# Edge messages of a graph network: written once to ranked places in eight tables and summed by node afterwards, in place of being summed per tile and added into four tables

## The chip, the cores and the metric

The kernel runs on one core of a Trainium2 chip. The metric is the device time of one execution in microseconds. Times of three executions before the change are given below. One further execution was profiled, and every duration of a single instruction in this document comes from it.

## The reference

There are 6250 nodes with 48 features and 200,000 edges, sorted by `dst`. Two layers follow one another. The first one, cut to what the change touches:

```
gate = silu(edge_attr @ W1.T + b1) @ W2.T + b2          # 200000 x 48
gate = gate + sum(emb[type[src]] * (emb[type[dst]] @ adaptW.T))
msg  = gate * h[dst] * (cw * node_mult[dst])[:, None]   # cw: a cosine of edge_weight
agg  = segment_sum(msg, src)                            # by the node src
tot  = segment_sum(node_mult[dst], src)
x    = x + layernorm(h + agg / tot) * gamma + beta
```

The second layer propagates five times: `m = segment_sum(w * h[row], col)`, `h = 0.2 m + 0.8 x`, over the same edges with `w` from the degrees. The kernel does it with a dense matrix of edge counts. Nothing in it is changed.

## The kernel before

The program has four stages, with a barrier of all engines between them.

- **Setup** (L198 to L428). The edge indices are loaded so that a partition holds an edge of each tile. A tile is 125 edges, there are `T` = 1600 tiles. `lo_c` is the index (0 to 49) of the group of 125 nodes to which `src` belongs. GpSimd gathers for each node the row of its type (`image`, 50 indirect gathers at L258) and eight rows of `dst` (`found`, L266, which wait for `tile_known` from VectorE). VectorE splits the node features in three bf16 parts (L330 to L334) and SyncE writes them to DRAM as `node_parts`. ScalarE's queue clears the four tables `msg_acc` (L295).
- **Edge loop** (`layer1_windows`). A half `h` is 8 tiles, there are 200 halves (`NH`), two per round `b` of the loop, with buffers `par` = 0 and 1. SyncE loads attributes, keys and a window of `node_parts` (L633 to L647). TensorE transposes the attributes, computes the gate (`ps_mlp`, `ps_gate`), picks node types (`ps_z`) and node rows (`ps_rows`, 24 matmuls at L728) with one-hots that VectorE made (`hi_t`, `dst_t`), and counts the edges of the second layer (`ps_count`, L750) with the one-hots `code_hot` and `hi_hot`. VectorE's `same` (L918) tells which edges of a tile have the same `src`, and how many precede. `combine` (L738) sums the messages of equal `src` within a tile by 8 matmuls of f32, each of which the profile shows as two instructions; ScalarE copies the sums out (`sums`, L825). GpSimd adds each tile's rows into a DRAM table with an indirect DMA that accumulates (L665), where only the first edge of each `src` has a real row as its `target`. Tile `i` goes to table `i % 4`, and each add waits for the one before it on its table. `target` (L967) is written by VectorE once the adds of the half before last have landed.
- **Node stage** (L476 to L547). SyncE loads the row of counts and the four tables (L482), VectorE adds them up (L524), the degrees go to DRAM and back (L485, L488), and VectorE does the layer norms on 125 x 2400 elements.
- **Propagation** (L1595 and around), bound by TensorE.

The order on each engine is written by hand: the five functions `sync`, `gpsimd`, `tensor`, `scalar` and `vector`, with semaphores by name. In the queue of VectorE a half stands in this order: `same`, `junk_lo` (picks the type), one `code_hot`, `junk_z` (picks the logit from `ps_rows`), another `code_hot`, `adapt_cw`, the one-hots of the next half, `hi_hot`, seven `code_hot`, `target`, `msg`. TensorE can begin `ps_rows` of the next half only when `msg` has read the bank (`msg_ready`).

## Time and profile before

| | us |
|---|---|
| median of 3 executions | 4236.68 (4230.67 to 4237.1) |
| the profiled execution: device time | 4240.32 |
| the profiled execution: span of its instructions | 4238.4 |
| setup, to the first load of the loop | 0 to 285.4 |
| edge loop | 285.4 to 3413.7 |
| node stage | 3413.7 to 3504.9 |
| propagation | 3504.9 to 4238.4 |

The profiled execution is 3.6 us above the median. Busy shares over the span are 71% for TensorE, 59% for VectorE, 44% for ScalarE and 62% for GpSimd. They mix the four stages, which have different limits, so each stage is read on its own: first the table of stages, then within the loop the idle time of each engine and what ended it. "Issue" in a row is time in which the engine waited for nothing that the profile shows. Rows of GpSimd's indirect DMAs show the time in which GpSimd prepares the transfer, not the transfer.

### The profile page before, as it was taken

The page shows a single profiled execution, that of the slowest core. Times are in us where ns is not written, and L with a number is a line of the kernel's source. Part 1 is how long each engine was busy: PE and PEld are TensorE (multiplying, and loading weights), DVE is VectorE, ACT ScalarE, POOL GpSimd, SP SyncE. Part 2 cuts the span into 40 slices and gives each one's busy share as a digit, 9 for nine tenths or more (in the row PEclk, how much of TensorE's full clock was granted, in tenths as well). Part 3 has the DMA queues.
Part 4 walks back from the last instruction along what each step waited for, and adds up shares of the span by engine and source line. Part 5 has one row for each costly group of instructions (what it writes and reads, how often), then busy time and mean ns, then how long its engine had stood idle before and what let it go on. Part 6 is the DMA issues. An engine that isn't in the chain of part 4 may idle for free. (4 is left out here: it accounts for less than half of the span.)

```text
span 4238.4 us, 85839 instructions
## 1 busy us (share of the span) xinstructions
PE 3030.2 (71%) x18617; PEld 2264.5 (53%) x18617; DVE 2497.0 (59%) x14193; ACT 1872.7 (44%) x4874; POOL 2607.4 (62%) x1673
## 2 busy tenths in 40 slices
PE   0117777777777777777777777776777708999999
PEld 0015555556555555565555565555555505666666
DVE  1537777777777677777777777677777653111110
ACT  0006555565655655556566656565655500000000
POOL 0708888888888888888888888888878810000000
PEclk9757777777777777867777777777777658999999
DMA  4536666665666666666666666666666517676665
GB/s 43 146 93 102 94 93 94 96 96 95 96 91 94 95 94 97 96 93 95 94 97 95 96 95 96 89 95 97 96 94 94 69 54 293 247 284 250 254 260 210
DMA packets 628355, 515.46 MB, mean 122 GB/s; under 512 B 459450, under 2 KB 617747, under 8 KB 619476
## 3 DMA queue, kind: packets, MB, share of 16 engines
q1 hardware_dynamic: 330915, 420.22, 32.1%
q0 software_dynamic: 235456, 47.11, 24.7%
q10 hardware_dynamic: 61925, 47.34, 3.5%
q8 instruction: 36, 0.59, 0.1%
q14 instruction: 23, 0.19, 0.0%
HBM read 417.71 MB, written 96.70 MB: 121 GB/s over the span
## 5 line engine op out<-in xcount | busy, mean ns | idle before, releaser
L665 POOL DMA_INDIRECT msg_acc<-sums,target x1600 | 2520.9, 1576 | 598.7 <-issue 437.3
L728 PE MATMUL ps_rows<-window,dst_t 128*128 128x168 bf16 x4800 | 573.8, 300 | 478.2 <-DVE msg L973 477.3
L728 PEld LDWEIGHTS ps_rows<-window,dst_t 128*128 128x128 bf16 x4800 | 522.6, 127 | 560.7 <-issue 301.0
L1595 PE MATMUL ps_prop<-chunk,y_parts 125*96 125x504 fp8e4 (+1 forms) x3000 | 622.5, 367 | 0.0
L750 PE MATMUL ps_count<-code_hot,hi_hot 128*128 128x400 bf16 x1800 | 496.1, 392 | 172.6 <-ACT slab L831 172.6
L967 DVE TENSOR_SCALAR target<-firsts,trash 125x8 int32<-125x8 f32 x200 | 51.9, 260 | 841.9 <-DMA msg_acc<-sums,target 841.9
L738 PE MATMUL ps_sum<-msg,same 125*125 125x49 f32 x3200 | 518.7, 330 | 4.8 <-issue 4.8
L738 PEld LDWEIGHTS ps_sum<-msg,same 125*125 125x125 f32 x3200 | 511.6, 252 | 5.2 <-issue 5.2
L939 DVE TENSOR_SCALAR code_hot<-code_iota,code_in 128x400 bf16<-128x400 f16 x1800 | 502.5, 333 | 0.0
L814 ACT ACTIVATE gate<-ps_gate,adapt_cw,edge_cols 125x48 f32<-125x48 f32 x1600 | 496.8, 408 | 0.0
L1595 PEld LDWEIGHTS ps_prop<-chunk,y_parts 125*96 125x96 f16 x3000 | 361.4, 123 | 237.1
L750 PEld LDWEIGHTS ps_count<-code_hot,hi_hot 128*128 128x128 bf16 x1800 | 244.3, 150 | 401.7 <-ACT slab L831 266.9
L825 ACT ACTIVATE sums<-ps_sum 125x392 f32<-125x392 f32 x200 | 99.3, 497 | 801.8 <-PE ps_sum L738 553.9
L918 DVE SCALAR_TENSOR_TENSOR same<-src_keys,edge_cols,tri 125x125 f32<-125x125 int16 x1600 | 448.6, 345 | 0.0
L946 DVE SCALAR_TENSOR_TENSOR junk_z<-free_idx,ztype,ps_rows 125x119 bf16<-125x119 f32 x1600 | 428.1, 333 | 1.5 <-PE ps_rows L728 1.5
L842 ACT ACTIVATE off_code<-code_iota,code_in 128x400 bf16<-128x400 f16 x600 | 330.6, 617 | 128.8 <-DVE hi_in L688 128.8
L831 ACT ACTIVATE slab<-ps_count 128x400 fp8e4<-128x400 f32 x600 | 306.0, 510 | 167.4 <-PE ps_count L750 165.9
L1623 DVE TENSOR_TENSOR t<-ps_node,yn 125x192 f32<-125x192 f32 (+1 forms) x65 | 22.7, 350 | 587.0 <-PE ps_node L1573 587.0
L1607 ACT ACTIVATE sums_t<-ps_prop 96x500 f32<-96x500 f32 (+1 forms) x65 | 36.8, 566 | 697.9 <-PE ps_prop L1595 697.9
L848 ACT ACTIVATE code_hot<-off_code,ones_col 128x400 bf16<-128x400 bf16 x600 | 333.1, 617 | 23.7
L928 DVE SCALAR_TENSOR_TENSOR junk_lo<-free_idx,edge_cols,ps_z 125x50 bf16<-125x50 f32 x1600 | 315.7, 263 | 4.0 <-PE ps_z L709 4.0
L702 PE MATMUL ps_mlp<-attr_t,w_pair 80*96 80x500 f32 x400 | 278.5, 787 | 24.1 <-ACT attr_t L794 24.1
(186 smaller groups left out, 3352.2 us busy)
## 6 DMA issues: line engine op xcount, KB each, us to landing
chunk<-counts SPq DMA_DIRECT2D x55, 3150.0 KB, 10.0
dst_keys<-dst_rows SPq DMA_DIRECT2D x200, 250.0 KB
src_keys<-src_rows SPq DMA_DIRECT2D x200, 244.1 KB
hi_keys<-hi_rows SPq DMA_DIRECT2D x200, 244.1 KB
counts<-slab ACTq DMA_DIRECT2D x200, 200.0 KB
attr<-in_edge_attr_dram SPq DMA_DIRECT2D x200, 156.2 KB
msg_acc<-sums,target POOLq DMA_INDIRECT x1600
window<-node_parts SPq DMA_DIRECT2D x200, 126.0 KB
```

The source lines that it names most:

```text
L665: p.indirect_dma_start(msg_acc[k], bass.IndirectOffsetOnAxis(ap=target[:, par, i:i + 1], axis=0), sums[:, par, i, :], None, compute_op=ALU ...
L728: m = t.matmul(ps_row[:, i // RB, GW * (i % RB):GW * (i % RB + 1)], dst_t[:, par, TE * i:TE * i + P], window[:, par, k, :], start=(k == 0) ...
L738: m = t.matmul(ps_sum[0:TE, (H + 1) * i:(H + 1) * (i + 1)], same[:, par, i, :], msg[:, par, i, :], start=True, stop=True)
L750: m = t.matmul(ps_bank(k)[:, 0:GN * LO], hi_hot[:, par, :, i], code_hot[:, par, i, :], start=(i % GT == 0), stop=(i % GT == GT - 1))
L814: m = a.activation(gate[:, par, i, :], ps_gate[0:TE, H * i:H * i + H], ACT.Identity, bias=adapt_cw[:, par, i:i + 1], scale=cw_c[:, bass.ds ...
L842: m = a.activation(off_code[:, i, :], code_iota[:, :], ACT.Square, bias=code_in[:, par, HG - 1, i:i + 1], scale=-1.0)
L848: m = a.activation(code_hot[:, par, (HG - 1) * GT + i, :], off_code[:, i, :], ACT.Relu, bias=ones[:, :], scale=-1.0)
L918: m = v.scalar_tensor_tensor(same[:, par, i, :], src_keys[:, par, TE * i:TE * i + TE], src_c[:, bass.ds(h * HT + i, 1)], tri[0:TE, :], ALU ...
L928: m = v.scalar_tensor_tensor(junk_lo[:, i, :], free_idx[0:TE, 0:LO], lo_c[:, bass.ds(h * HT + i, 1)], ps_z[0:TE, LO * i:LO * i + LO], ALU. ...
L939: return v.tensor_scalar(code_hot[:, par, i, :], code_iota[:, :], code_in[:, par, i // GT, i % GT:i % GT + 1], None, ALU.is_equal)
L946: m = v.scalar_tensor_tensor(junk_z[:, i, :], free_idx[0:TE, 0:NEL], ztype[:, par, i:i + 1], ps_row[0:TE, i // RB, GW * (i % RB) + H + 1:G ...
L1595: m = t.matmul(ps[0:2 * H, n % BANKS, 0:w], y_parts[:, s % 2, j, :], source[:, :, j, :], start=(j == 0), stop=(j == LO - 1))
```

## The change

In words:

- **Tables.** There are eight tables `msg_tab` of 32,000 rows and 128 spare ones, 50 floats wide. A row range of `CAP` = 640 rows belongs to each of the 50 node groups. Tile `i` of a half writes table `i`. Every edge has a row of its own: 640 times its group, plus its rank among the edges of that group and that table so far. Row element 49 holds which node of the group it is (`hi_f`).
- **Ranks.** TensorE computes them in `rank`, three matmuls of 400 columns (the base 640 i, the running counts `cum`, and the count within the tile from the one-hots `lo_hot`), and `advance`, two more, gives the new running counts, which ScalarE copies to `cum` (`come`) in the same half. VectorE picks the value with `rank_at` and `place`. A pick of the type by a product and a reduction (`z_at`, `ztype`) with the same one-hots replaces the eight `junk_lo`.
- **Gone from the loop**: `same`, `firsts`, `combine` and its copy, the load of `src_keys`, the copies of column `H` to `msg`.
- **Scatter.** GpSimd writes `msg` itself with an indirect DMA without accumulation, tile by tile in three bands (3, 3 and 2 tiles) as the bands of `msg` come. Each waits for the write of the half before on its table. `rows`, `gates`, `junk_z`, `adapt_cw` and `msg` are cut in the same bands.
- **Order.** On VectorE the one-hots of the next half (`lo_hot`, `hi_t`, `dst_t`) and its codes now come before `junk_z`, and `msg` before `hi_hot` and the last five `code_hot`. On TensorE `types` moves ahead of `rows`.
- **A new stage at the end of the loop.** 100 units, two per node group, each of 20 blocks of 128 rows. SyncE loads 4 x 128 KB per unit into a ring of three, VectorE splits the values in three bf16 parts (two operations on 1000 elements) and makes 14 one-hots of 128 columns (one operation on 1792 elements), ScalarE makes the other six, TensorE sums by node in 20 matmuls of 147 columns, and VectorE collects the result per group. Nothing else is left to run beside it.
- **Setup.** A count of the edges of every group and table tells whether 640 rows are enough (otherwise another branch runs): 50 operations of VectorE on 1600 elements with a ring of three, and 200 matmuls of 400 columns, ahead of VectorE's wait for `loaded_order`. The gathers of `image` use 128 partitions in place of 125. Clearing is 48 DMAs, 51.2 MB in all in place of 5 MB: four tables behind the weights on ScalarE's queue, four behind the first square root.
- **Node stage.** `agg` is there already. The loads of the four tables and the three additions are gone.

The core of the diff. `...` marks lines left out.

```diff
+MW = H + 2
+CAP = 5 * P
+TAB_ROWS = LO * CAP
...
+                    clear(0, NOW)
                     a.wait_ge(angle, 1)
...
-                    for t in msg_acc:
-                        a.dma_start(t.rearrange("(p r) f -> p (r f)", p=P), zeros[:, :]).then_inc(zeroed, 16)
                     root(a, 1)
+                    clear(NOW, HT)
...
+                    for j in range(LO):
+                        t.wait_ge(bucket_ready, j + 1)
+                        for n in range(4):
+                            m = t.matmul(ps_q[0:LO, 0:T // 4], one_column[:, LO - 1 - j:2 * LO - 1 - j],
+                                         in_bucket[:, j % 3, T // 4 * n:T // 4 * (n + 1)], start=(j == 0 and n == 0),
...
+                    for j in range(LO):
+                        if j >= 3:
+                            v.wait_ge(bucket_mm, j - 2)
+                        v.tensor_scalar(in_bucket[:, j % 3, :], lo_keys, float(j), None, ALU.is_equal
+                                        ).then_inc(bucket_ready, 1)
                     v.wait_ge(loaded_order, 16 * 6)
...
-                p.indirect_dma_start(msg_acc[k], bass.IndirectOffsetOnAxis(ap=target[:, par, i:i + 1], axis=0),
-                                     sums[:, par, i, :], None, compute_op=ALU.add).then_inc(added[k], 16)
+            for g in BANDS:
+                p.wait_ge(msg_ready, h * NBAND + g + 1)
+                p.sem_inc(passed, 1)
+                for i in range(HT)[band(g)]:
+                    p.wait_ge(scattered[i], h * SCATTERS)
                     p.sem_inc(passed, 1)
+                    p.indirect_dma_start(msg_tab[i], bass.IndirectOffsetOnAxis(ap=target[:, par, i:i + 1], axis=0),
+                                         msg[:, par, i, :], None).then_inc(scattered[i], 16)
...
+            t.matmul(out, cap_row[:, :], stream_row[:, :, :].rearrange("o i j -> o (i j)"), start=True, stop=False)
+            t.matmul(out, one_row[:, :], cum[:, :], start=False, stop=False)
+            t.matmul(out, below[:, :], hot, start=False, stop=True).then_inc(rank_mm, 1)
...
             if soon or par == 0:
+                rank(b + par, 1 - par)
+                types(b + par, 1 - par)
                 rows(b + par, 1 - par)
-            combine(b, par)
...
+        for u in range(UNITS):
+            j, s = u // 2, u % 2
+            t.wait_ge(nodes_hot, u + 1)
+            t.wait_ge(last_nodes_hot, u + 1)
+            t.wait_ge(low_ready, u + 1)
...
-            combined(b, par, isinstance(b, int) and b == 0)
...
+            if soon or par == 0:
+                come(b + par, 1 - par)
             counted(b, par, 0)
...
+            v.wait_ge(placed, h + 1)
+            v.tensor_copy(target[0:TE, par, :], place[:, par, :]).then_inc(target_ready, 1)
+            v.tensor_copy(msg[0:TE, par, :, H + 1:MW], cols(hi_f, h).unsqueeze(2))
+            message(b, par, 0)
+            code_rows(NBAND)
+            message(b, par, 1)
+            if more:
+                places(b + par, 1 - par, first)
+            message(b, par, 2)
...
+            v.tensor_tensor(rest, whole, upper(whole), ALU.subtract).then_inc(rest_ready, 1)
+            v.wait_ge(keys_sb, u + 1)
+            v.tensor_tensor(hot_nodes[:, u % RING, :, :], node_iota_t[:, :, :],
+                            unit_keys[:, u % RING, :].unsqueeze(1).to_broadcast([P, P, WIDE]), ALU.is_equal
+                            ).then_inc(nodes_hot, 1)
+            v.wait_ge(rest_ready, u + 1)
+            v.tensor_tensor(low, rest, upper(rest), ALU.subtract).then_inc(low_ready, 1)
```

VectorE, one half in the middle of the edge loop, before. `junk_lo` picks the node type, `junk_z` the logit, `edge_cols` are the columns `src_c` or `lo_c`.

```order
L918 SCALAR_TENSOR_TENSOR same,count<-src_keys,edge_cols,tri 125x125 x8
L923 SCALAR_TENSOR_TENSOR firsts<-count,src_less 125x8
L928 SCALAR_TENSOR_TENSOR junk_lo,ztype<-free_idx,edge_cols,ps_z 125x50 x8
L939 TENSOR_SCALAR code_hot<-code_iota,code_in 128x400
L946 SCALAR_TENSOR_TENSOR junk_z,adapt<-free_idx,ztype,ps_rows 125x119 x8
L939 TENSOR_SCALAR code_hot<-code_iota,code_in 128x400
L952 TENSOR_TENSOR adapt_cw<-adapt,edge_cols 125x8
L908 TENSOR_SCALAR hi_t<-hi_keys,part_idx 125x1000
L910 TENSOR_SCALAR dst_t<-dst_keys,window_col 128x1000
```

The same place after, from the start of a half to its first message band (the left operand `agg` is the space in which the keys lie).

```order
L1067 TENSOR_TENSOR z_at<-ps_z,lo_hot 125x400
L1070 TENSOR_REDUCE ztype<-z_at 125x8
L1039 TENSOR_TENSOR lo_hot<-lo_iota,agg 125x400
L1030 TENSOR_SCALAR hi_t<-hi_keys,part_idx 125x1000
L1032 TENSOR_SCALAR dst_t<-dst_keys,window_col 128x1000
L764 TENSOR_TENSOR code_in<-pair_in,group_code 128x12
L766 CAST hi_in<-pair_in 128x12
L1088 SCALAR_TENSOR_TENSOR junk_z,adapt<-free_idx,ztype,ps_rows 125x119 x3
L1082 TENSOR_SCALAR code_hot<-code_iota,code_in 128x400
L1094 TENSOR_TENSOR adapt_cw<-adapt,edge_cols 125x3
```

The sixteen picks `same` and `junk_lo` are gone, three operations on 400 elements stand in their place, and the one-hots moved ahead of `junk_z`. Five lines further down in the same half, behind `target`, stand the messages and the ranks of the next half.

```order
L1058 TENSOR_TENSOR msg<-gate,ps_rows 125x3x49
L1082 TENSOR_SCALAR code_hot<-code_iota,code_in 128x400
L1058 TENSOR_TENSOR msg<-gate,ps_rows 125x3x49
L1048 TENSOR_TENSOR rank_at<-ps_rank,lo_hot 125x400
L1053 TENSOR_REDUCE place<-rank_at 125x8
L1058 TENSOR_TENSOR msg<-gate,ps_rows 125x2x49
L1109 TENSOR_TENSOR hi_hot<-hi_iota,hi_in 128x1500
L1082 TENSOR_SCALAR code_hot<-code_iota,code_in 128x400 x5
```

Before, `hi_hot` and seven `code_hot` came ahead of `target` and `msg`; now the messages come first.

TensorE, one half of the loop, after (`cum` and `lo_hot` are the moving operands of the ranks).

```order
L818 MATMUL ps_rank<-stream_row,cap_row 128x400
L819 MATMUL ps_rank<-cum,one_row 128x400
L820 MATMUL ps_rank<-lo_hot,w_below 128x400
L787 MATMUL ps_z<-ntype_bf,hi_t 128x50 x8
L807 MATMUL ps_rows<-window,dst_t 128x168 x9
L796 MATMUL ps_gate<-w_pair,hid 125x96 x4
L774 MATMUL ps_mlp<-ident,attr 80x125 x4
L825 MATMUL ps_rank<-cum,one_row 128x400
L826 MATMUL ps_rank<-lo_hot,w_all_ones 128x400
```

The eight f32 matmuls of `ps_sum` are gone, five of 400 columns are new, two of them just ahead of the first group of counts.

## Rows read from the trace of the kernel before

**Rows 1.** Stretch, us; busy of PE, PEld, DVE, ACT, POOL; PE clock, DMA share, GB/s.
```profile
285.40:3413.70 3128.30, 2293.28 (x14800) 1802.06 (x14800) 2213.52 (x13608) 1829.44 (x4801) 2524.46 (x1603) 0.75 0.62 94
3413.70:3504.90 91.20, 0.64 (x3) 0.37 (x3) 64.27 (x37) 2.02 (x4) 0.00 (x0) 0.50 0.14 58
```
**Rows 2.** GpSimd's groups: out<-in, count | busy us, mean ns | idle before, releasers.
```profile
L665 POOL DMA_INDIRECT msg_acc<-sums,target x1600 | 2520.9, 1576 | 598.7 <-issue 437.3 <-DMA msg_acc<-sums,target 128.9 <-ACT sums L825 32.6
L258 POOL DMA_INDIRECT image<-logit_tab,ntype x50 | 69.6, 1391 | 126.0 <-DMA logit_tab<-logit_parts 111.1 <-issue 14.9
L266 POOL DMA_INDIRECT found<-in_dst_dram,tile_at_i x8 | 8.4, 1048 | 2.4 <-issue 2.4
```
**Rows 3.** GpSimd's timeline, setup and end of loop. Start, us, operation [idle before].
```profile
168.22 3.80 POOL L258 DMA_INDIRECT image<-logit_tab,ntype  x1 [0.30 <-issue]
...
210.70 1.21 POOL L258 DMA_INDIRECT image<-logit_tab,ntype  x1 [0.30 <-issue]
...
3407.08 1.55 POOL L665 DMA_INDIRECT msg_acc<-sums,target  x1 [0.30 <-issue]
```
**Rows 4.** Waits between 1000 and 3000 us: total, times, longest.
```profile
DVE target L967 <- DMA msg_acc<-sums,target: 555.0, 130, 5.7
...
PE ps_rows L728 <- DVE msg L973: 315.1, 122, 5.8
```
**Rows 5.** VectorE's timeline over one half of the loop.
```profile
2005.44 0.34 DVE L918 SCALAR_TENSOR_TENSOR same<-src_keys,edge_cols,tri 125x125 f32<-125x125 int16 x1
...
2007.98 0.27 DVE L928 SCALAR_TENSOR_TENSOR junk_lo<-free_idx,edge_cols,ps_z 125x50 bf16<-125x50 f32 x1
...
2009.48 0.32 DVE L939 TENSOR_SCALAR code_hot<-code_iota,code_in 128x400 bf16<-128x400 f16 x1
...
2013.09 0.94 DVE L956 TENSOR_TENSOR hi_hot<-hi_iota,hi_in 128x1500 bf16<-128x1500 bf16 x1
...
2013.94 1.83 DVE L939 TENSOR_SCALAR code_hot<-code_iota,code_in 128x400 bf16<-128x400 f16 x7
...
2019.84 0.23 DVE L967 TENSOR_SCALAR target<-firsts,trash 125x8 int32<-125x8 f32 x1 [4.07 <-DMA msg_acc<-sums,target]
```
**Rows 6.** TensorE's timeline near the end of the loop, at both clocks.
```profile
3351.79 3.28 PE L728 MATMUL ps_rows<-window,dst_t 128*128 128x168 bf16 x22
...
3366.75 1.90 PE L728 MATMUL ps_rows<-window,dst_t 128*128 128x168 bf16 x24
...
3371.12 0.67 PE L750 MATMUL ps_count<-code_hot,hi_hot 128*128 128x400 bf16 x3
...
3381.57 3.57 PE L738 MATMUL ps_sum<-msg,same 125*125 125x49 f32 x16 [4.82 <-issue]
...
3384.94 1.20 PE L750 MATMUL ps_count<-code_hot,hi_hot 128*128 128x400 bf16 x3
```
**Rows 7.** ScalarE's groups in the loop.
```profile
L814 ACT ACTIVATE gate<-ps_gate,adapt_cw,edge_cols 125x48 f32<-125x48 f32 x1600 | 496.8, 408 | 0.0
L848 ACT ACTIVATE code_hot<-off_code,ones_col 128x400 bf16<-128x400 bf16 x600 | 333.1, 617 | 23.7
...
L825 ACT ACTIVATE sums<-ps_sum 125x392 f32<-125x392 f32 x200 | 99.3, 497 | 801.8 <-PE ps_sum L738 553.9 <-DMA msg_acc<-sums,target 245.8 <-issue 1.2
```
**Rows 8.** VectorE's timeline in setup and the node stage.
```profile
115.47 0.20 DVE L369 CAST window_f<-window_row 1x100 f32<-1x100 int32 x1 [8.11 <-DMA dst_next<-in_dst_dram]
...
138.27 0.20 DVE L383 CAST tile_at_i<-tile_at 128x8 int32<-128x8 f32 x1
...
214.65 1.43 DVE L330 CAST image<-rows 125x1225 bf16<-125x1225 f32 x1 [35.33 <-DMA image<-logit_tab,ntype]
...
3436.16 2.71 DVE L524 TENSOR_TENSOR agg<-tabs 125x2450 f32<-125x2450 f32 x1 [6.76 <-DMA tabs<-msg_acc]
...
3457.00 0.20 DVE L528 TENSOR_SCALAR stat<-ps_degree 125x50 f32<-125x50 f32 x1
```
**Rows 9.** The page's part 6: operation, count, KB each, median us from issue to landing.
```profile
chunk<-counts SPq DMA_DIRECT2D x55, 3150.0 KB, 10.0
```

491 lines of the change are left out of this document (314 added, 177 removed).

## The prediction

> **What bounds the kernel now.** I read the table of stages first. The edge loop holds 3128 of the 4238 us and moves only 94 GB/s, with TensorE's clock at 0.75 of full speed on average [rows 1]. So the loop is where the change can win, and the question is which engine sets its period. Second, the groups of GpSimd [rows 2]: 1600 accumulating scatters of 1.576 us each, and 437.3 + 128.9 us of idle time between them, which is 0.354 each. That is 1.93 us a scatter, 15.44 us for the eight of a half, 3088 us for 200 halves: the whole loop but its start and its end. The reader is to see that "issue" gaps of 0.30 us stand between scatters even where nothing is waited for [rows 3], so GpSimd is busy or issuing nearly all the time. Third, the waits [rows 4]: VectorE waits 4.3 us per half at `target` for landed scatters (555.0 over 130 halves), and TensorE 315.1 us in the same stretch for VectorE's `msg`, which stands behind `target`. These are the consequence of GpSimd's pace, handed on. Fourth, the order of VectorE in one half [rows 5]: from `same` at 2005.44 to `target` at 2019.84 are 14.40 us, 4.07 of them the wait, so 10.33 of work, and some 0.8 for `target` and `msg`: 11.1 us.
>
> Propagation is not touched. I price the change in four pieces: setup, loop period, the new stage, node stage.
>
> **Loop: GpSimd.** Eight indirect DMAs per half remain, with the same waits and increments beside each, so the 0.30 of issue stays. Their own price is not in the trace, because no scatter without accumulation is. The bounds are 1.05 us (L266, 128 indices, no accumulation), 1.39 (L258, 125 indices, some stretched; 1.21 when undisturbed [rows 3]) and 1.58 (the scatter as it is, 128 indices) [rows 2]. With issue: 8 x 1.35 = 10.8, 8 x 1.51 = 12.1, 8 x 1.88 = 15.0 us a half. I take the first, since it shares with the new scatter both the 128 indices and the missing accumulation. This is the weakest choice of the sum, and both other ends stay for the range or a rival.
>
> **Loop: VectorE.** It loses `same` and `firsts` (2005.44 to 2007.98, 2.54 us) and `junk_lo` (to 2009.48, 1.50) [rows 5]: 11.1 - 4.0 = 7.1. It gains five operations on 400 elements (`z_at`, its reduction, `lo_hot`, `rank_at`, `place`). An f32 operation on 2450 elements takes 2.71 us [rows 8], 1.04 to 1.1 ns an element, so 400 take 0.44 plus about 0.15 fixed: 0.6 each, 3.0 in all. Two more `adapt_cw`, the copy of `hi_f` and eight waits in place of four: 0.7. Sum 10.8 us. Its wait at `target` stays in the program, now for writes of the half before last, which land long before if GpSimd is at 10.8.
>
> **Loop: ScalarE.** Busy 1829.4 / 200 = 9.15 us [rows 1]. The copy `sums` goes (0.50 [rows 7]), so do three small copies of column `H` (estimated 0.45), and `come` on 400 elements comes (as `sums`, 0.50): 8.7. Within a half it also waits: the slab of counts 0 must be out before counts 1 run, `hid` needs a matmul of TensorE's between, and `come` waits for `advance`, which now stands ahead of counts 0 in TensorE's queue. I estimate 2 us of such waits. Sum 10.7.
>
> **Loop: TensorE.** Busy 2293.3 / 200 = 11.5 us at the mixed clock of 0.75 [rows 1]. `ps_sum` goes: 16 instructions, 3.57 us at the low level and about half at the full one, taken as 2.6. Five matmuls of 400 columns come: a group of three takes 0.67 at full clock and 1.20 at half [rows 6], so five take 1.1 to 2.0, taken as 1.5. Sum 10.4 at the same mix; all at full clock about 8.5, all at half about 15. The falls of the clock have a visible cause: `ps_rows` ran in 1.90 us for 24 at 3366.75 but 3.28 for 22 at 3351.79, and the slow `ps_sum` at 3381.57 came after 4.82 us of idle time [rows 6]. With `msg` moved ahead of `hi_hot` and no 4 us wait at `target`, I find no gap above about 1.5 us in TensorE's new order, so its clock should rise.
>
> **The period.** GpSimd 10.8, VectorE 10.8, ScalarE 10.7, TensorE 8.5 to 10.4: four chains of nearly the same length, which hand work to each other twice per half. I add 1.0 us for the coupling and take 11.8 us. The bounds are 11.0 (no coupling) and 12.8. Gain: 3088 - 200 x 11.8 = 728 us (bounds 530 to 890). The load of `src_keys` goes with it; at a DMA share of 0.62 [rows 1] I give that nothing, since SyncE's loads run a half ahead.
>
> **The new stage.** Nothing covers it. Per unit, VectorE: two f32 operations on 1000 elements (1.04 + 0.15 = 1.2 each, by the 2.71 for 2450 [rows 8]), one bf16 one on 1792 (0.94 for 1500 [rows 5]: 1.1), and half a collect, 0.15: 3.6. ScalarE: six squares of 128 columns between 0.41 (48 columns) and 0.62 (400) [rows 7], issued about 0.36 apart: 2.2, then a relu on 768 columns, about 1.0, a copy of 0.2 and a wait for its own result, 0.2: 3.6. TensorE: 20 matmuls of 147 columns at 1.90 / 24 = 0.08 to 3.28 / 22 = 0.15 [rows 6]: 1.6 to 3.0. DMA: 512 KB at 3150 KB in 10.0 us [rows 9]: 1.6. The ring of three closes a circle: issue and landing, about 5, VectorE or ScalarE 3.6, TensorE 2.2, semaphores 0.8, together 11.6, a third of which is 3.9. I take 3.9 a unit (3.5 to 4.8), 390 us, and 10 for the first load and the last sum: +400 us (360 to 490).
>
> **Setup.** VectorE's 50 bucket operations begin where it now idles for 8.11 us [rows 8]. TensorE's 200 matmuls of 400 columns set their pace: 0.22 to 0.40 each [rows 6], 45 to 80 us; I take 50. So the rest of VectorE's chain is 42 us late, and `tile_known`, written at 138.3 [rows 8], comes at 181. GpSimd was not waiting for it before, as it was still at its first gathers. Now it is, and 38 indirect DMAs at 1.35 follow: 51 us, to 232. Before, its last gather ended at 211.9 [rows 3], and VectorE waited for it until 214.65 [rows 8]. That is +20 (15 to 60, the upper end with slow matmuls and 1.69 a gather). The clearing is 51.2 MB in place of 5: at 315 GB/s [rows 9] 163 us of all DMA engines, in two parts of 81. The first lies beside the edge loads and the 50 bucket operations, the second beside the gathers and the writes of `node_parts`, which it can delay. I take 15 us (0 to 45). GpSimd's four new iotas and VectorE's new constants: 5. Sum +40 (20 to 110).
>
> **Node stage.** VectorE idled from 3429.40 and its last addition ended with the degrees at 3457.00 [rows 8]. The degrees' way out and back stood behind the table loads on SyncE's queue. Without them I give it 9 us: -19 (0 to -23).
>
> **Sum.** 4238.4 + 40 - 728 + 400 - 19 = 3931 us of span. Around it lie 1.9 us in the profiled execution, which was 3.6 above the median: 3930 us. At the bounds of period, unit and setup taken together in part, the case runs from 3740 to 4130.
>
> **Rivals.**
> - Scatter as dear as now, 1.58. Half the row is the same instruction, and it is the nearest in direction: it writes to DRAM. Against it: accumulation is what sets it apart from L266. Then GpSimd keeps 15.0 us a half, +3.2 x 200 = 640: 4570 us, slower than before, since the new stage and setup are paid for nothing. It decides from 8 x (price + 0.30) = 13.3 us, a price of 1.37 us. Chance 0.15.
> - TensorE's clock does not rise, or the chains lock at 14 us. For it: the clock is 0.75 now, and at half clock TensorE alone needs 15 us [rows 1, 6]. Against: the cause of the idle time goes. 3930 + 440 = 4370. Chance 0.08.
> - GpSimd is held up by VectorE. Gathers in setup took 3.80 in place of 1.21 us beside long operations of VectorE [rows 3]. In the loop the mean of 1.576 is hardly above the last, undisturbed 1.55 [rows 2, 3], so short operations cost it 0.2 us a half now. If each VectorE operation of one source blocked it instead, nine `code_hot` of 0.26 and two one-hots of 0.4 (3.1 us) would come on top of 10.8: 13.9, giving 4350. Chance 0.06. The Trainium skill, SBUF — State Buffer, "Who interferes with whom", says that VectorE in a two-port mode and GpSimd exclude each other for the whole instruction, and that preparing such DMAs is hit. By that rule in full the case is this one; this trace shows it for the long operations of setup and not for the short ones of the loop.
> - The new stage at 6 us a unit, if loading takes 10 us through the ring: 4140, still faster. Chance 0.03.
> - The kernel takes the other branch because a group passes 640 rows. Mean 500 and spread 22 by chance over groups and tables, so below 0.01, counted in none.
>
> **How the numbers follow.** Likeliest: 3930 (3740 to 4130), chance 0.68. Range 3740 to 4400: it takes in the second, third and fourth rival and leaves out the first, 0.15, and some 0.05 at the ends. A measurement tells 0.2%, some 8 us, from no change. Faster: 0.68 + 0.03 = 0.71; the break-even period is 13.3 us, so of the 0.14 of the two middle rivals 0.02 falls on "the same" and the rest on slower: 0.27.
>
> **What would show it.** Right: scatter rows of about 1.05 us with GpSimd idle waiting for `msg`; the loop's clock above 0.85; a period of 11 to 12.8; no wait of VectorE for landed scatters; 100 units in 350 to 480 us with VectorE and ScalarE over 85% busy; gathers ending near 232. Wrong: scatter rows above 1.37; TensorE's gaps above 3 us in the loop; a setup over 395 us because clearing still runs at the barrier.

## The result, and the profile after

| | us |
|---|---|
| before, median of 4 executions beside it | 4236.89 (4230.67 to 4242.68) |
| after, median of 4 executions | 3617.95 (3613.57 to 3621.94) |
| ratio, 95% interval | 0.8539 (0.8522 to 0.8557) |
| the profiled execution after: span | 3619.0 |

The kernel became 619 us faster; 307 were predicted. The stages after, as in [rows 1] (us; busy of PE, PEld, DVE, ACT, POOL; PE clock, DMA share, GB/s): setup, loop, new stage, node stage, propagation.

```profile
0.00:386.40 386.40, 53.18 (x264) 31.81 (x264) 116.07 (x206) 4.44 (x4) 73.38 (x71) 0.77 0.63 189
386.40:2472.00 2085.60, 1715.99 (x12600) 1173.73 (x12600) 1972.98 (x8615) 1772.86 (x4201) 1575.84 (x1607) 0.94 0.46 117
2472.00:2819.50 347.50, 231.73 (x2000) 208.74 (x2000) 335.26 (x350) 288.98 (x800) 0.00 (x0) 0.65 0.54 149
2819.50:2885.60 66.10, 0.56 (x3) 0.36 (x3) 55.83 (x32) 2.02 (x4) 0.00 (x0) 0.52 0.02 6
2885.60:3619.00 733.40, 717.89 (x3750) 451.51 (x3750) 132.30 (x400) 36.88 (x65) 0.00 (x0) 0.99 0.66 260
```

| stage | before | after | change | predicted |
|---|---|---|---|---|
| setup | 285.4 | 386.4 | +101 | +40 |
| loop | 3128.3 | 2085.6 | -1043 | -728 |
| new stage | | 347.5 | +348 | +400 |
| node stage | 91.2 | 66.1 | -25 | -19 |
| propagation | 733.5 | 733.4 | 0 | 0 |
| sum | | | -619 | -307 |

The difference of 312 us between the two is made of 315 in the loop, 52 in the new stage and 6 in the node stage, less 61 in setup, which went the other way. The loop's groups of GpSimd, as in [rows 2]:

```profile
L741 POOL DMA_INDIRECT msg_tab<-msg,target x1600 | 1566.5, 979 | 507.5 <-issue 358.6 <-DMA msg_tab<-msg,target 76.2 <-DVE msg L1058 71.5
L271 POOL DMA_INDIRECT image<-logit_tab,ntype x50 | 59.8, 1196 | 188.6 <-DMA logit_tab<-logit_parts 173.6 <-issue 14.9
```

The scatter is at 0.98 in place of 1.58 us. Its idle time of 507.5 holds 20 us ahead of the first one and, behind that, the same 0.30 of issue for each, whatever its label. Waits between 500 and 2400 us, as in [rows 4] (total, times, longest):

```profile
POOL msg_tab L741 <- issue: 331.2, 1087, 0.4
...
PE ps_rows L807 <- DVE msg L1058: 263.0, 315, 1.8
...
DVE target L1101 <- DMA msg_tab<-msg,target: 61.3, 178, 0.5
```

TensorE's wait for the messages is still there, but none is longer than 1.8 us (5.8 before), and its clock is 0.94. VectorE's wait at `target` is 0.34 us a half in place of 4.3. VectorE, one half of the loop, as in [rows 5]:

```profile
1002.85 0.55 DVE L1067 TENSOR_TENSOR z_at<-ps_z,lo_hot 125x400 bf16<-125x400 f32 x1
...
1008.86 0.39 DVE L1101 CAST target<-place 125x8 int32<-125x8 f32 x1 [0.34 <-DMA msg_tab<-msg,target]
...
1009.73 0.57 DVE L1048 TENSOR_TENSOR rank_at<-ps_rank,lo_hot 125x400 f32<-125x400 f32 x1
...
1010.98 0.93 DVE L1109 TENSOR_TENSOR hi_hot<-hi_iota,hi_in 128x1500 bf16<-128x1500 bf16 x1
...
1013.06 0.55 DVE L1067 TENSOR_TENSOR z_at<-ps_z,lo_hot 125x400 bf16<-125x400 f32 x1
```

The period is 1013.06 - 1002.85 = 10.21 us, 11.8 predicted. VectorE has no other idle time in it. GpSimd's 1251 scatters between 600 and 2200 us are 8 per 10.23 us as well. GpSimd's only idle time is its 0.30 of issue, and VectorE's only idle time is the 0.34 at `target`: two engines look full, and the profile alone does not tell which one sets the pace.

VectorE in the new stage and in setup, and SyncE's queue in setup:

```profile
2488.38 1.19 DVE L1141 TENSOR_TENSOR parts_in<-parts_in 128x1000 f32<-128x1000 f32 x1
2489.49 1.08 DVE L1143 TENSOR_TENSOR code_hot<-node_iota_t,unit_keys 128x1792 bf16<-128x1792 bf16 x1
2490.49 1.19 DVE L1147 TENSOR_TENSOR parts_in<-parts_in 128x1000 f32<-128x1000 f32 x1
2491.60 1.19 DVE L1141 TENSOR_TENSOR parts_in<-parts_in 128x1000 f32<-128x1000 f32 x1
```
```profile
173.56 29.67 DVE L400 TENSOR_SCALAR image<-image 125x1600 bf16<-125x1600 bf16 x44 [0.58 <-PE ps_q L330]
...
290.21 1.43 DVE L357 CAST image<-rows 125x1225 bf16<-125x1225 f32 x1 [23.44 <-DMA image<-logit_tab,ntype]
```
```profile
73.33 80.27 SPq L222 DMA_DIRECT2D rows<-in_dst_dram  x1
...
167.14 42.84 SPq L238 DMA_DIRECT2D code_pairs<-no_pair  x1
...
297.61 50.66 SPq L251 DMA_DIRECT2D node_parts<-image  x2
348.30 30.36 SPq L254 DMA_DIRECT2D node_parts<-zeros  x1
386.38 0.32 SPq L695 DMA_DIRECT2D attr<-in_edge_attr_dram  x1
```

The new stage goes at VectorE's pace without a gap, 3.22 us a unit and 3.33 with half of a collect. In setup the load of `tile_first` (1600 single elements, into `rows`) held SyncE's queue for 80.3 us; the same load took 19.85 before (L209 there). All that follows, the bucket count included, is 60 us later than planned, and VectorE meets GpSimd's last gather at 290 in place of 215 [rows 8], where the prediction had that gather end near 232.

### The profile page after: what moved, and what is told of

Its sections match the earlier page's. It is cut to its first block and busy times, and to the rows that moved or that the text cites. A ratio compares the mean times of both kernels' runs of the same rounds, so it can differ in the third digit from the quotient of the medians.

```text
span 3619.0 us, 81958 instructions
## 1 busy us (share of the span) xinstructions
PE 2719.4 (75%) x18617; PEld 1866.1 (52%) x18617; DVE 2612.4 (72%) x9603; ACT 2105.2 (58%) x5074; POOL 1649.2 (46%) x1677
## 5 line engine op out<-in xcount | busy, mean ns | idle before, releaser
L741 POOL DMA_INDIRECT msg_tab<-msg,target x1600 | 1566.5, 979 | 507.5 <-issue 358.6
L807 PE MATMUL ps_rows<-window,dst_t 128*128 128x168 bf16 x4800 | 479.7, 261 | 278.3 <-DVE msg L1058 277.8
L807 PEld LDWEIGHTS ps_rows<-window,dst_t 128*128 128x128 bf16 x4800 | 401.5, 108 | 329.9 <-DVE msg L1058 326.5
L837 PE MATMUL ps_count<-code_hot,hi_hot 128*128 128x400 bf16 x1800 | 413.3, 339 | 6.3 <-DVE code_hot L1082 4.5
L886 PE MATMUL ps_rows<-parts_in,code_hot 128*128 128x147 bf16 x1400 | 170.5, 297 | 127.1 <-DVE parts_in L1147 127.1
L796 PE MATMUL ps_gate<-w_pair,hid 97*125 97x96 f32 x1600 | 234.6, 295 | 0.0
L886 PEld LDWEIGHTS ps_rows<-parts_in,code_hot 128*128 128x128 bf16 x1400 | 148.9, 152 | 150.6 <-issue 150.6
L796 PEld LDWEIGHTS ps_gate<-w_pair,hid 97*125 97x125 f32 x1600 | 218.3, 212 | 0.0
L837 PE MATMUL ps_mlp<-code_hot,hi_hot 128*128 128x400 bf16 x600 | 147.5, 355 | 54.4 <-ACT hid L902 54.4
L1109 DVE TENSOR_TENSOR hi_hot<-hi_iota,hi_in 128x1500 bf16<-128x1500 bf16 x200 | 186.4, 932 | 0.0
```

The lines of the kernel that those rows point to most:

```text
L741: p.indirect_dma_start(msg_tab[i], bass.IndirectOffsetOnAxis(ap=target[:, par, i:i + 1], axis=0), msg[:, par, i, :], None).then_inc(scatte ...
L796: m = t.matmul(ps_gate[0:TE, 2 * H * k:2 * H * k + 2 * H], hid[:, par, TE * k:TE * k + TE], w2_pair[:, :], start=True, stop=True)
L807: m = t.matmul(ps_row[:, g, GW * (i % RB):GW * (i % RB + 1)], dst_t[:, par, TE * i:TE * i + P], window[:, par, k, :], start=(k == 0), stop ...
L837: m = t.matmul(ps_bank(k)[:, 0:GN * LO], hi_hot[:, par, :, i], code_hot[:, par, i, :], start=(i % GT == 0), stop=(i % GT == GT - 1))
L886: m = t.matmul(ps_row[:, j % 2, 0:3 * (H + 1)].rearrange("p (k f) -> p k f", k=3), hot_nodes[:, u % RING, :, i] if i < WIDE else hot_last[ ...
```

## The experiments

All times are medians of 4 executions (5 for the last two), each beside 7 to 9 executions of the kernel before, whose median was 4232.1 to 4239.6.

### What the scatter's price hangs on

**acc**: the changed kernel, accumulating.

```diff
-                                         msg[:, par, i, :], None).then_inc(scattered[i], 16)
+                                         msg[:, par, i, :], None, compute_op=ALU.add).then_inc(scattered[i], 16)
```

> The changed kernel with one word put back: the scatter of the loop accumulates again into its table (the tables are cleared and every row is written once, so the values stay the same). Theory A, the price of preparing an indirect DMA hangs on whether it accumulates: the scatter row goes from 0.98 back to about 1.55 us, GpSimd needs 8 x (1.55 + 0.30) = 14.8 us a half in place of 10.2, and the kernel takes 3618 + 200 x 4.6 = 4540 us (4480 to 4600), with VectorE waiting some 4.5 us a half at `target`. Rival, the price fell for another reason (it writes msg directly, its rows are 50 floats wide, nothing waits in front of it): the row stays near 1.0 and the time within 3600 to 3650 us.

Measured 4636.0 us, ratio to before 1.0945 (1.0922 to 1.0969): slower than before the change. Its scatters, and VectorE's wait at `target` between 1000 and 2500 us:

```profile
L741 POOL DMA_INDIRECT msg_tab<-msg,target x1600 | 2582.1, 1614 | 508.0 <-issue 415.4 <-DVE msg L1058 51.2 <-DMA msg_tab<-msg,target 39.9
```
```profile
DVE target L1101 <- DMA msg_tab<-msg,target: 510.4, 97, 6.1
```

Same data, same rows, same waits, and each scatter takes 1.61 in place of 0.98 us. VectorE waits 5.3 us a half again and the clock is 0.81 in the loop. Theory A holds; the run took 100 us more than expected since the row was 1.61, not 1.55, and the period 15.4. (The 1.61 is a mean with the scatters that VectorE stretched; half of them took 1.55 or less.)

**before_plain**: the kernel before, not accumulating.

```diff
-                                     sums[:, par, i, :], None, compute_op=ALU.add).then_inc(added[k], 16)
+                                     sums[:, par, i, :], None).then_inc(added[k], 16)
```

> The kernel before with one word taken away: its eight scatters per half no longer accumulate, so the sums that the tables hold are left out of the computation; all else, the waits of each scatter for the one before on its table too, stays. By theory A each scatter takes 0.97 to 1.0 us and GpSimd could do a half in 10.2 us. VectorE's work in the old order is 11.1 us (10.33 measured from `same` to the wait, and `target` and `msg`), and TensorE has 11.5 us of work at the old mix of the clock, less at the full one. So the period falls from 15.44 to between 11.1 and 12.5 us: 4237 - 200 x 3.6 = 3510 us at 11.8 (3360 to 3640 us). If the waits on the four tables (a write must land before the next one on its table is sent) bind in place of it, the gain is under 300 us, above 3940.

Measured 3612.4 us, ratio 0.8518 (0.8494 to 0.8542), inside the expected range.

```profile
L665 POOL DMA_INDIRECT msg_acc<-sums,target x1600 | 1624.3, 1015 | 869.3 <-DMA msg_acc<-sums,target 371.1 <-issue 368.2 <-ACT sums L825 130.0
```

One word in the old kernel gives as much as the whole change. Its 1036 scatters between 600 and 2200 us make a period of 12.36 us, against 15.40 before and 10.23 after, and the clock rises to 0.88 there in the old order too. So the rest of the change is worth another 2.1 us x 200 = 426 us in the loop, and the new stage, setup and node stage (+348 + 101 - 25 = 424) take them back. GpSimd idles 0.53 us a scatter in this run, 0.22 more than its issue, partly for the write before on its table and partly for `sums`; which part of the change removes that is not shown. The old kernel can't keep that word, since its tables need the sums; the change pays for the right to leave out the accumulation.

### What sets the period of 10.2 us

**seven**: one scatter of eight left out, and with it every wait for it.

```diff
...
-                for i in range(HT)[band(g)]:
+                for i in range(HT - 1)[band(g)]:
...
```

> The changed kernel with one scatter of eight left out in each half (the messages of tile 7 are not written; its table stays at zero and is still read). Theory G, GpSimd still sets the period (8 x (0.96 + 0.30) = 10.1 us of 10.2): the period falls until VectorE binds, whose first free half at the loop's start took 9.76 us: 3618 - 200 x 0.43 = 3530 us (3510 to 3550). Theory V, VectorE sets it (work of 9.85 and 0.34 us of idle before `target`, together 10.19): at most the 0.34 goes if that idle time was a wait for landing, 3550 us, and nothing if it is the cost of eight wait instructions, 3618. Theory C, the chains are coupled as the prediction priced (1.0 us): no change beyond 10 us.

Measured 3624.8 us: no gain. Theory G, that GpSimd alone holds the period, falls: beyond its issue GpSimd had some 0.75 us of idle time per half and the period stayed, at 10.29.

**plus4**: four spare one-hots on VectorE.

```diff
+            for i in range(4):
+                v.tensor_scalar(extra[:, 400 * i:400 * i + 400], code_iota[:, :], code_in[:, par, 0, 0:1], None,
+                                ALU.is_equal)
             for i in range(NBAND + 1, (HG - 1) * GT):
```

> The changed kernel with four more one-hots of 400 columns on VectorE in each half, written to a spare place and read by nobody (0.26 us apart, 1.04 us a half). Theory G (VectorE has 0.4 us of slack in 10.2): +0.64 x 200 = +128 us, 3746 (3725 to 3770). Theory V (no slack): +1.04 x 200 = +208 us, 3826 (3805 to 3850).

Measured 3840.5 us, +222, as theory V says (+208, up to 3850 us): VectorE has no slack.

**seven_less2**: the scatter left out and two one-hots as well.

```diff
...
-            for i in range(NBAND + 1, (HG - 1) * GT):
+            for i in range(NBAND + 1, (HG - 1) * GT - 2):
```

> The changed kernel with one scatter of eight (tile 7) and two of VectorE's nine one-hots `code_hot` left out in each half, so messages and edge counts are incomplete. Leaving out the scatter alone changed nothing, 3625 us. Theory V, VectorE's work alone sets the period and no coupling stands beside it: 2 x 0.26 x 200 = -104 us against that run, 3521 us (3505 to 3540); GpSimd, at 7 x 1.27 = 8.9 us, has room. Theory C, the other chains hold the period at 10.2 us as well (ScalarE's row of work is 8.9 us, TensorE's 8.6, and each waits for the others twice per half): less than half of it comes, above 3570 us.

Measured 3542.2 us, 83 below seven, of 104 expected, and 2 us outside the range of theory V. The period is 7 scatters of 1600 / 1134, 9.88 us. The chains of ScalarE and TensorE do not hold it at 10.2: if they cost anything here, it is at most the missing 0.1 us.

**less2**: the two one-hots left out, all eight scatters kept.

> The changed kernel with two of VectorE's nine one-hots `code_hot` left out in each half (edge counts are incomplete), and all eight scatters kept. Theory T, a tie: GpSimd at 8 x (0.977 + 0.305) = 10.25 us and VectorE at 10.2 to 10.3 us a half hold the period each for itself. Then this alone gives next to nothing, 3600 to 3622 us, as the scatter left out alone gave nothing, while both together gave 83 us. Theory V, VectorE alone holds it: the same 83 us as between the runs seven and seven_less2, 3535 us.

Measured 3654.4 us, ratio 0.8626 (0.8608 to 0.8644): 36 us slower than the changed kernel, with less work. Neither theory had that, though the tie is half of it: GpSimd has no idle time beyond its issue, and VectorE now waits 0.77 us a half at `target` in place of 0.34. In this run's trace GpSimd at one place, and VectorE beside it:

```profile
1058.16 0.95 POOL L741 DMA_INDIRECT msg_tab<-msg,target  x1 [0.31 <-DVE msg L1059]
1059.42 1.64 POOL L741 DMA_INDIRECT msg_tab<-msg,target  x1 [0.30 <-issue]
1061.36 0.96 POOL L741 DMA_INDIRECT msg_tab<-msg,target  x1 [0.30 <-issue]
```
```profile
1059.29 0.93 DVE L1110 TENSOR_TENSOR hi_hot<-hi_iota,hi_in 128x1500 bf16<-128x1500 bf16 x1
```

A scatter that starts 0.13 us into `hi_hot` takes 1.64 in place of 0.96 and ends 0.84 us after `hi_hot`. After the change, at the place shown above, the scatter starts 0.13 us ahead of `hi_hot` (at 1010.98) and takes 0.96, although `hi_hot` runs beside most of it:

```profile
1010.85 0.96 POOL L741 DMA_INDIRECT msg_tab<-msg,target  x1 [0.30 <-issue]
1012.12 0.96 POOL L741 DMA_INDIRECT msg_tab<-msg,target  x1 [0.30 <-issue]
```

So it counts what VectorE is doing when a scatter starts. After the change only 24 of the 1600 scatters are above 1.1 us, in less2 128 are. The two engines do not drift apart in less2; they stand at another distance. In the changed kernel the first scatter of a half starts 4.0 us behind the end of the first `msg` in 135 of the 200 halves. In less2 it is 5.0 us in 133 of them, since VectorE runs ahead until `target` holds it, and 80 of the 128 stretched scatters are the seventh of their half. The same shows where GpSimd waits for VectorE: in seven the distance is 1.0 us in 187 halves, and the second scatter of a half is stretched in 186 of them and the fourth in 182. GpSimd over 600 to 2200 us in all runs of this part (idle time of any cause, per scatter; period from the count):

| run | scatters | mean us | idle us | period us | above 1.1 us |
|---|---|---|---|---|---|
| after | 1251 | 0.975 | 0.305 | 10.23 | 24 of 1600 |
| less2 | 1228 | 0.998 | 0.305 | 10.42 | 128 |
| nohi | 1228 | 0.999 | 0.305 | 10.42 | 140 |
| msg_last | 1193 | 1.037 | 0.305 | 10.73 | 254 |
| waits16 | 1166 | 1.037 | 0.336 | 10.98 | 306 |
| plus4 | 1125 | 1.019 | 0.404 | 11.38 | 270 |
| seven (7 a half) | 1088 | 1.060 | 0.412 | 10.29 | 379 of 1400 |
| seven_less2 (7) | 1134 | 0.993 | 0.419 | 9.88 | 197 of 1400 |

Where idle is 0.305, GpSimd never waits: after, less2, nohi, msg_last. Where it is above 0.4, GpSimd waits for VectorE: seven, plus4, seven_less2. In after both engines are full.

**nohi**: `hi_hot` left out, which is the longest of these operations.

```diff
...
-            v.tensor_tensor(hi_hot[:, par, 0:TE, :], hi_iota[:, :, :],
-                            hi_in[:, par, :, :].rearrange("p k i -> p (k i)").unsqueeze(1)
-                            .to_broadcast([P, TE, HG * GT]), ALU.is_equal)
```

> The changed kernel with VectorE's one-hot `hi_hot` (one operation on 1500 elements, 0.93 us) left out in each half, so the edge counts are incomplete; eight scatters and nine `code_hot` stay. Theory K: GpSimd is stretched only where a scatter starts while VectorE runs an operation with two operands in SBUF (`hi_hot`, `lo_hot`); in the run less2 the scatters that started beside `hi_hot` took 1.65 us in place of 0.96, and this is why less work on VectorE made the kernel slower. Without `hi_hot` the rows above 1.5 us are gone, the mean is 0.96 to 0.99 us, GpSimd needs 10.1 to 10.3 us a half: 3590 to 3625 us. Rival, any shift of VectorE's work against GpSimd's stretches the scatters: mean 1.00 or more, 3640 us or more, as in less2. Theory V, VectorE alone sets the period: 0.85 x 200 = -170 us, 3450 us.

Measured 3649.8 us. Theory V alone is out (no gain at all for 0.85 us less work). Theory K is right that no scatter is above 1.35 us any more, and wrong in the sum: as many as in less2 are stretched a little. Those that start beside `lo_hot`, also with two operands in SBUF, take 1.26 on average, and those beside one-hots of one operand 1.01 (`code_hot`), 1.05 (`dst_t`) and 1.06 (`hi_t`). So the other distance between the engines costs 0.02 us a scatter even without the long operation.

**msg_last**: `hi_hot` and the one-hots ahead of the messages, as before.

```diff
+            v.tensor_tensor(hi_hot[:, par, 0:TE, :], hi_iota[:, :, :],
+                            hi_in[:, par, :, :].rearrange("p k i -> p (k i)").unsqueeze(1)
+                            .to_broadcast([P, TE, HG * GT]), ALU.is_equal)
+            for i in range(NBAND, (HG - 1) * GT):
+                m = code_rows(i)
+            m.then_inc(hot_ready, 1)
             if not first:
                 for c in range(HT):
                     v.wait_ge(scattered[c], (h - 1) * SCATTERS)
...
```

> The changed kernel with VectorE's order of before at this one place: `hi_hot` and the six remaining `code_hot` stand ahead of `target` and the messages again. VectorE's work is the same. Theory V: the period stays at 10.2 us as long as TensorE's `rows` of the next half, which wait for the messages, end before `junk_z` asks for them; 4.4 us of VectorE's work stand between in place of 6.7, and `rows` with `types` ahead take about 2.5 to 3: 3618 us (3605 to 3660). Rival, the order is what lifts TensorE's clock: messages 2.3 us later leave TensorE idle for that long in each half, the granted clock falls to 0.85 or below, and at the half clock `rows` alone are 3.3 us: period 11 to 12 us, 3780 to 3980 us.

Measured 3717.7 us, +100, between both. The clock stayed at 0.94, against the rival, and the period rose to 10.73, against theory V. GpSimd has no idle time beyond its issue, and 8 x (1.037 - 0.975) = 0.5 us of longer scatters are the whole rise. That is what this part of the order is worth here: 100 us, and not through the clock.

**waits16**: VectorE's eight waits ahead of `target` twice.

```diff
-                for c in range(HT):
+                for c in [*range(HT)] * 2:
                     v.wait_ge(scattered[c], (h - 1) * SCATTERS)
```

> The changed kernel with VectorE's eight waits ahead of `target` written twice: sixteen wait instructions on semaphores that have long reached their value. Theory W, the 0.34 us of idle time that the trace puts down to landed scatters is the time of the eight wait instructions themselves (0.31 us with seven of them): +0.31 to +0.34 us a half, 3618 + 65 = 3683 us (3670 to 3695). Rival, it is a wait for GpSimd's writes (GpSimd has no idle time but its issue): the second eight are free within it, 3610 to 3625 us.

Measured 3762.4 us, +144, where theory W had +65. The gap went from 0.34 to 0.73 us; with seven waits it was 0.31. So it is the price of the wait instructions, 0.04 to 0.05 each, and the label "DMA" on the 0.34 us at `target` names no transfer that was waited for. But the kernel lost 0.75 us a half for 0.39 of them. On GpSimd's side the 0.75 are 0.5 of longer scatters and 0.25 of idle time; what makes VectorE that slow is not shown.

### What the setup's 101 us are

**clear1**: one table cleared, and read eight times.

```diff
-                    clear(0, NOW)
+                    clear(0, 1)
...
-                    clear(NOW, HT)
...
```

> The changed kernel with one table cleared in place of eight; the units of the new stage read that table in place of each of the eight, so the sums of the other seven are left out, while loads and arithmetic have the same size. It prices the clearing. Theory S, the clearing makes the setup 101 us longer together with the bucket count: the load of single elements falls back by 60 us and the last writes before the barrier by 25, so setup ends at 300 in place of 386 and the kernel takes 3533 us (3515 to 3550). Rival, most of the 101 us are the bucket count and GpSimd's wait for `tile_known` behind it: above 3580 us.

Measured 3550.9 us, -67 for seven tables of eight; its setup ends at 308.5, 78 us earlier. **nobucket**, without the 50 operations and 200 matmuls:

> The changed kernel without the count of edges by group and table in setup (50 operations of VectorE, 200 matmuls), its flag taken as fixed. Theory: VectorE's chain behind it comes 36 us earlier (166.5 to 203 in the trace), so `tile_known` is there before GpSimd's first twenty gathers end and GpSimd's gap of 17.2 us goes; the write of `node_parts` then starts 17 us earlier, but stands beside more of the second part of the clearing: -10 to -17 us, 3601 to 3608 us. Rival, the chain in front of the gathers counts in full: -36 us, 3582 us.

Measured 3589.6 us, -28, between both; its setup ends at 362.7, 24 us earlier. The kernel before cleared 5 MB too, about as much as the one table that clear1 keeps, so nothing is to be added for it. The two make 78 + 24 = 102 us by the ends of setup, for the +101, and 95 by the times.

**late**: clearing held back until the keys have landed.

```diff
+                    a.wait_ge(loaded_order, 16 * 6)
                     clear(0, NOW)
```

> The changed kernel with one wait added on ScalarE's queue: the first half of the clearing starts only when SyncE's six loads of keys have landed. Theory: the 61 us by which the setup is longer than predicted come from that clearing (25 MB in long pieces) standing beside SyncE's load of 1600 single elements (`tile_first`), whose issue took 80 us in place of 20. So it goes back to 20, everything behind it comes 60 us earlier, and the first part runs beside the bucket count and gathers: 3618 - 60 = 3558 us (3545 to 3590). Rival, clearing costs the same wherever it stands (some 63 us of DMA time per part delay whatever is beside it): 3600 to 3630 us.

Measured 3602.2 us, -16 of 60. SyncE's queue in that run:

```profile
73.30 19.85 SPq L222 DMA_DIRECT2D rows<-in_dst_dram  x1
...
106.70 178.43 SPq L238 DMA_DIRECT2D code_pairs<-no_pair  x1
```

`tile_first` is back at 19.85 us, and the wait has moved to the next transfer of small pieces, `code_pairs` (42.84 in the changed kernel). **fine**: the clearing in pieces of a fifth of the length.

```diff
...
-                                            zeros[:, 0:end - c]).then_inc(zeroed, 16)
...
+                                            zeros[:, 0:w].unsqueeze(1).to_broadcast([P, n, w])).then_inc(zeroed, 16)
```

> The changed kernel with the clearing in pieces of 1.96 KB in place of 9.8 KB per descriptor, the same bytes, tables and places in the queues. Theory D: each small piece of a transfer on another queue waits for about one long piece in its DMA engine; `tile_first` has 1600 pieces, 100 per engine, and its issue took 60 us longer, 0.6 us each. With a fifth of the length its issue takes 20 + 12 to 25 = 32 to 45 us in place of 80, and the kernel 3618 - 40 = 3578 us (3560 to 3600), if the clearing itself does not get longer than about 155 us. Rival, the bytes that stand ahead of it count and not the length of a piece: 3610 to 3640 us.

Measured 3640.1 us, 22 slower: the rival holds, theory D falls.

```profile
73.47 91.83 SPq L222 DMA_DIRECT2D rows<-in_dst_dram  x1
```

The small load waits out the clearing beside it, in long pieces or short ones. It takes its own 20 us and about as long as the clearing: with 6 MB, some 15 us at 415 GB/s, it took 34.8 (clear1), with 26 MB 80.3, and with the short pieces 91.8, as the clearing itself went at only 335 GB/s. **best6** and **best** put the clearing elsewhere, the second one as follows:

```diff
-                    clear(0, NOW)
+                    a.wait_ge(pairs_out, 16)
+                    clear(0, 3)
...
+                    clear(3, 5)
                     root(a, 1)
-                    clear(NOW, HT)
+                    clear(5, HT)
...
-                    node_rows(0, 2 * LO // 5)
+                    node_rows(0, LATE)
                     p.wait_ge(tile_known, 1)
...
```

> As the run late, and two more edits: GpSimd gathers 37 rows of types before it waits for `tile_known` in place of 20 (the gap of 17 us in its queue is filled), and six of eight tables are cleared in the first part, so that 13 MB in place of 26 MB lie beside the write of `node_parts` at the end of setup (81 us from the last piece of VectorE to the barrier, 56 in the kernel before). Against late: -17 for the gap, and -12 to -20 for the second part, if the first does not slow the gathers: 3558 - 32 = 3526 us (3505 to 3560).

> The changed kernel with three edits in setup: clearing starts when the write of `code_pairs` (12,800 pieces of 128 bytes) has landed, so that neither it nor the single elements stand beside the long pieces; it is issued as 3, 2 and 3 tables around ScalarE's sine and square root; GpSimd gathers 37 rows of types before it waits for `tile_known`. In the run late the wait only moved from one set of small pieces to the next (the issue behind `code_pairs` took 178 us). Theory P, small pieces beside long ones are what costs: clearing runs from about 165 to 292 us and the setup ends near 335 in place of 386, 3567 us (3545 to 3590). Rival, 51 MB at 400 GB/s cost some 85 us of setup wherever they stand: 3600 us or more, as with late and best6.

Measured 3603.9 and 3602.6 us. Three places of the clearing (late, best6, best) give the same time within 2 us, as the rival says. But its reason, that 51 MB (some 127 us of all DMA engines at 400 GB/s) cost the same wherever they stand, is not shown. In best the clearing runs from 152 to 291 us, and SyncE and VectorE show what waited:

```profile
180.07 6.59 SPq L245 DMA_DIRECT2D src_rows<-src_out  x1
...
301.07 25.29 SPq L252 DMA_DIRECT2D node_parts<-image  x2
```
```profile
249.51 1.43 DVE L364 CAST image<-rows 125x1225 bf16<-125x1225 f32 x1
```

The 48 copies of key rows (`src_rows`, `dst_rows`, `hi_rows`), 0.34 us of SyncE each when alone, took up to 6.6 us beside the clearing and held the queue until 296. So the write of `node_parts`, whose data VectorE had finished at 250.9, began at 301.1. In clear1 it began at 245.1, and from there to the end of setup both need 63.4 us: the 56 us between them are this wait alone. In late and best6 the write also began some 50 to 64 us after its data, at 307. So the wait moved along SyncE's queue, from `tile_first` to `code_pairs` and from there to these copies; a run in which nothing of that queue stands behind the clearing was not made. Both kernels once more, on one chip:

> The changed kernel itself, beside the next run on the same chip: 3618 us (3608 to 3626).

> The run best once more, in more rounds, to tell whether it beats the changed kernel on the same chip: 3602 us (3594 to 3610), 0.3 to 0.6% below it. Its setup ended at 364.8 us in place of 386.4, so 16 to 21 us are expected and nothing elsewhere.

Measured 3616.5 (3612.7 to 3619.4) and 3599.7 (3596.2 to 3606.5) us, ratios to before 0.8544 (0.8532 to 0.8556) and 0.8508 (0.8496 to 0.8520). The version best beats both kernels, the changed one by 17 us or 0.5%.

## Why the prediction was wrong in size

3930 us was forecast, with 3740 as the low end; 3618 was measured. The direction and the mechanism came true. Terms of the sum failed, the loop's coupling above all.

- **The bound before, and its cause: right; the new price: too high.** GpSimd's accumulating scatters held the loop, and acc and before_plain show that their price is the accumulation. I took 1.05 us from the gather of 128 indices; it is 0.958 undisturbed and 0.979 on average, below my lower bound of 1.05. 8 x (0.98 + 0.305) = 10.3 in place of 10.8: 100 us. The trace of before already had the better price: the 1.05 is a mean of eight gathers [rows 2] with one in it that was stretched.

```profile
153.22 0.94 POOL L266 DMA_INDIRECT found<-in_dst_dram,tile_at_i  x1 [0.30 <-issue]
154.46 1.75 POOL L266 DMA_INDIRECT found<-in_dst_dram,tile_at_i  x1 [0.30 <-issue]
```

- **VectorE: mis-sized.** 10.8 predicted, 9.85 of work and 0.34 of waits measured. For the new operations I added durations where operations overlap in the queue: a `junk_z` has 0.33 us and stands 0.26 us behind the one ahead; the five new operations took 2.6 together in place of 3.0, the small ones (0.7 predicted with the waits) little but the waits.
- **ScalarE: mis-sized.** 10.7 predicted; it is busy for 1772.9 / 200 = 8.9 us, and its waits cost nothing, since they fall in its own slack.
- **The coupling: the step that failed.** "I add 1.0 us for the coupling and take 11.8 us", with 11.0 as the lower bound. There is none of that size: seven_less2 went down to 9.88. With the right prices and no coupling the sum is 10.2 to 10.3, and that is what was measured. Why the chains hinder each other so little no run tells; the double buffers are the likely reason. These two terms, 0.5 of price and 1.0 of coupling, are 300 of the 315 us of the loop. The bounds for it, 11.0 to 12.8, were bounds of an estimate without a row behind it.
- **TensorE's clock: right, for one of two reasons.** Above 0.85 was predicted, 0.94 came; 8.5 us of work at full clock were predicted, 1716 / 200 = 8.6 measured. I had argued that the messages going first and the end of the 4 us wait at `target` would raise it. In msg_last the messages do not go first, and the clock stays at 0.94 with a longest wait for `msg` of 3.4 us. In acc they do, but the wait at `target` is back and TensorE waits up to 6.6 us for `msg`: 0.81.
- **GpSimd held up by VectorE: the mechanism is there, the size was off.** I had 3.1 us a half. It is between 0.1 (after) and 0.6 (msg_last, waits16), since only a scatter that starts beside such an operation is stretched, by 0.8 us at most in less2.
- **The new stage: mis-sized.** 400 predicted, 348 measured, below the lower bound of 360. The circle of the ring (11.6 / 3 = 3.9) did not close: a landing takes 2.2 us in place of the 5 that I gave to issue and landing, so VectorE's own 3.33 is the pace (3.6 predicted for it, again without overlap). ScalarE was busy for 83% of the stage, not over 85%.
- **Setup: the clearing was mis-sized.** 15 us (0 to 45) predicted, 78 measured by the end of setup (clear1), 67 by the time. I looked at what it could delay on GpSimd's side and at the writes behind it, and not at SyncE's loads on the other queue, which were next to it. In late, best6 and best other transfers of the same queue stood behind the clearing. The bucket count took 36.6 us of VectorE in place of 50, and 28 us of the kernel in place of 20.
- **Node stage: right** within 6 us.

The rival of an unchanged price would have come out at 4570; acc, which is that case, took 4636.

## What to carry to other kernels

Price an engine's part of a period by the distance between the starts of its operations, not by their durations, and take the price of a single operation from an undisturbed one and not from a mean. Do not add a term for coupling without a row behind it: in this kernel, with two buffers for each hand-over, the period was the fullest engine's within 0.1 us. When two engines are level, take work from both, since from one alone it gives nothing and may cost, as in less2. A bulk clear is not free because its queue is idle: count what other queues load in that time, and when you move it, look along those queues to the end.

## What the runs showed of the hardware

- Preparing an indirect DMA of 128 rows of 200 bytes takes 0.96 us without accumulation and 1.55 with it when undisturbed, in the same kernel; the means are 0.98 and 1.61. A gather with 128 indices takes 0.94, one with 125 of the same table took 1.21 [rows 3].
- GpSimd's preparation is held up when it starts while VectorE runs an operation with two operands in SBUF. In setup after the change (GpSimd, then VectorE):

```profile
245.49 2.89 POOL L271 DMA_INDIRECT image<-logit_tab,ntype  x1 [0.30 <-issue]
248.69 2.38 POOL L271 DMA_INDIRECT image<-logit_tab,ntype  x1 [0.30 <-issue]
251.38 0.94 POOL L271 DMA_INDIRECT image<-logit_tab,ntype  x1 [0.30 <-issue]
```
```profile
244.91 2.66 DVE L133 TENSOR_TENSOR hn<-xn,stat 125x2400 f32<-125x2400 f32 x1
247.60 2.66 DVE L134 TENSOR_TENSOR agg<-hn 125x2400 f32<-125x2400 f32 x1
250.29 2.65 DVE L135 TENSOR_REDUCE stat<-agg 125x50 f32<-125x2400 f32 x1
```

  Each gather ends 0.8 us after the TENSOR_TENSOR beside it; beside the TENSOR_REDUCE of the same length it takes 0.94. Operations with one operand in SBUF cost less but not nothing: in the same setup the gathers beside the bucket count's TENSOR_SCALAR took 1.04 to 1.06. Operations that read one operand from PSUM (`z_at`, `junk_z`, `rank_at`) stretched no scatter beyond 1.00: 0.96 on average beside all of them. The Trainium skill, SBUF — State Buffer, "Who interferes with whom", says that a VectorE instruction with two SBUF inputs contends with a GpSimd instruction that reads SBUF and that `tensor_reduce` never does on this chip; this trace agrees, and shows it for the preparation of DMAs too.
- A load of 1600 single elements takes 20 us alone. Beside the bulk clear of another queue it takes about 20 us and the time of the clear: 80 us with pieces of 9.8 KB and 92 with pieces of 1.96 KB.
- A wait on a semaphore that is long there costs VectorE 0.04 to 0.05 us, and the profile may show it as a wait for the DMA.
